# The first layer's runs in another order, value buffers for each kind of attention, and rounded fp32 transposes

## The diff under test

- The first layer's runs go self 0, 1, 2, cross 0, self 3, cross 1, 2, 3, where they went self 0 to 3, cross 0 to 3.
- The values have a buffer pair for self and one for cross attention. A head has 9 columns, 8 of values and one of ones; a product still reads 32 columns, of which 23 are the next heads'. GpSimd clears them once at the start, and not again between the two kinds.
- The transposes of the first layer's maxima and outputs and of all layer norms read their data and the identity as rounded fp32 (F32R) in place of fp32. The identity's rounded copy is made at the start.
- The placing of the output jobs follows the job before, over runs too.

```diff
-RUNS = [(a, q) for a in range(2) for q in range(NQ)] + [(2, 0), (2, 1), (3, 0), (2, 2), (3, 1), (3, 2), (2, 3), (3, 3)]
+RUNS = [(0, 0), (0, 1), (0, 2), (1, 0), (0, 3), (1, 1), (1, 2), (1, 3)] + [(2, 0), (2, 1), (3, 0), (2, 2), (3, 1), (3, 2), (2, 3), (3, 3)]
...
+        joined = 0
...
-            place(max(first + 1, old + 7), ("v", r, 0), step)
+            v_old = t0[RUNS.index((a, q - 2))] + steps0(RUNS.index((a, q - 2))) + 7 if q >= 2 else 0
+            place(max(first + 1, v_old), ("v", r, 0), step)
...
-            at = 0
+
+            at = joined
             for g4 in range(4):
-                at = place(t0[r] + gs * (g4 + 1) + 4, ("ot", r, g4), *late)
+                at = place(max(at + 1, t0[r] + gs * (g4 + 1) + 4), ("ot", r, g4), *late)
             at = place(at + 2, ("back", r), *late)
-            at = place(at + 2, ("y", r), *late)
+            at = joined = place(at + 2, ("y", r), *late)
...
-        v0 = sb("v0", [128, 2, 4, H, 32])
+        V0 = 9 * H + 24
+        v0 = {0: sb("v0_own", [128, 2, 4, V0]), 1: sb("v0_ctx", [128, 2, 2, V0])}
...
+        xn, xn_r = [at(name, [128, QT, D], REGION - 2048, dt) for name, dt in (("xn", F32), ("xn_r", F32R))]
+        o_ext, o_ext_r = [at(name, [128, S], REGION - 4096, dt) for name, dt in (("o_ext", F32), ("o_ext_r", F32R))]
+        o_q, o_q_r = [at(name, [128, QT, D], REGION - 6144, dt) for name, dt in (("o_q", F32), ("o_q_r", F32R))]
+        neg_parts, neg_parts_r = [at(name, [128, 2, QT, 2, 2, 2], REGION - 6400, dt)
+                                  for name, dt in (("neg_parts", F32), ("neg_parts_r", F32R))]
+        ident_r = at("ident_r", [128, 128], REGION - 6912, F32R)
...
-                    pool.memset(v0[:], 0.0).then_inc(v0_ready, 1)
-                    pool.wait_ge(v0_ready, 1)
-                    pool.memset(v0[:, :, :, :, 8:9], 1.0).then_inc(v0_ready, 1)
+                    for layer in (0, 1):
+                        pool.memset(v0[layer][:], 0.0).then_inc(v0_ready, 1)
+                    pool.wait_ge(v0_ready, 2)
+                    pool.memset(v0[0][:, :, :, 8:9 * H:9], 1.0).then_inc(v0_ready, 1)
+
+                    pool.memset(v0[1][:, :, 0, 8:9 * H:9], 1.0).then_inc(v0_ready, 1)
+                    pool.memset(v0[1][0:SK - 128, :, 1, 8:9 * H:9], 1.0).then_inc(v0_ready, 1)
...
-                for r in (2, 3):
-                    if g == T0[r] + steps0(r) + 5:
-
-                        wait_values0(pool, r)
-                        pool.memset(v0[:, r % 2, 1], 0.0).then_inc(v0_cleared, 1)
-                        pool.wait_ge(v0_cleared, 2 * r - 3)
-                        pool.memset(v0[0:SK - 128, r % 2, 1, :, 8:9], 1.0).then_inc(v0_cleared, 1)
...
-                    last = pe.transpose(ps_g[:, 128 * t:128 * t + 128], xn[:, t, :], ident[:])
+                    last = pe.transpose(ps_g[:, 128 * t:128 * t + 128].bitcast(F32R), xn_r[:, t, :], ident_r[:])
...
-                        last = pe.transpose(ps_g[0:8, 128 * t:128 * t + 128],
-                                            neg_parts[:, n % 2, t].rearrange("q e l p -> q (e l p)"), ident[:])
+                        last = pe.transpose(ps_g[0:8, 128 * t:128 * t + 128].bitcast(F32R),
+                                            neg_parts_r[:, n % 2, t].rearrange("q e l p -> q (e l p)"), ident_r[:])
...
-                    last = pe.matmul(ps_o[32 * j:32 * j + 32, cols], v0[:, r % 2, kt, 4 * g4 + j, :],
+                    col = 9 * (4 * g4 + j)
+                    last = pe.matmul(ps_o[32 * j:32 * j + 32, cols], v0[a][:, q % 2, kt, col:col + 32],
...
-                        if r >= NQ:
-                            pe.wait_ge(v0_cleared, 2 * (r % 2) + 2)
...
+                    if q >= 2:
+
+                        wait_values0(dve, RUNS.index((a, q - 2)))
...
+            dve.wait_ge(ident_done, 4)
+            dve.tensor_copy(ident_r[:], ident[:]).then_inc(ident_done, 1)
```

More of the change, by code:

```diff
@@ L406, in build @@
         c_t = sb("c_t", [C, NQ, 256])
-        xn = sb("xn", [128, QT, D])
         stats = sb("stats", [128, QT, 6])
@@ L425, in build @@
         neg0 = sb("neg0", [128, 2, QT, 2, 2])
-        neg_parts = sb("neg_parts", [128, 2, QT, 2, 2, 2])
-        o_ext = sb("o_ext", [128, S])
         inverse = sb("inverse", [128, QT, 4])
-        o_q = sb("o_q", [128, QT, D])
+        xn, xn_r = [at(name, [128, QT, D], REGION - 2048, dt) for name, dt in (("xn", F32), ("xn_r", F32R))]
[4 more added lines that the diff above has]
+        ident_r = at("ident_r", [128, 128], REGION - 6912, F32R)
         o_back = o_q[:].rearrange("q t n -> q (t n)")
@@ L453, in build @@
         p_r = at("p_r", [128, NP, 2, S], REGION + 4 * S * (4 + NV + NO), F32R)
-        ident_r = at("ident_r", [128, 128], REGION + 4 * S * (4 + NV + NO + 2 * NP), F32R)
         ps_a = psum("ps_a", [128, 4, 512])
@@ L466, in build @@
         ident_done = sem("ident_done")
-        ident_r_done = sem("ident_r_done")
         rows_cleared = [sem("rows_cleared0"), sem("rows_cleared1")]
@@ L470, in build @@
         v0_ready = sem("v0_ready")
-        v0_cleared = sem("v0_cleared")
         scale_done = sem("scale_done")
@@ L758, in product @@
                     for t in range(QT):
-                        last = pe.transpose(ps_g[:, 128 * t:128 * t + 128], o_ext[:, 128 * t:128 * t + 128], ident[:])
+                        last = pe.transpose(ps_g[:, 128 * t:128 * t + 128].bitcast(F32R),
+                                            o_ext_r[:, 128 * t:128 * t + 128], ident_r[:])
                 elif kind == "back":
@@ L764, in product @@
                     for t in range(QT):
-                        last = pe.transpose(ps_g[:, 128 * t:128 * t + 128], o_q[:, t, :], ident[:])
+                        last = pe.transpose(ps_g[:, 128 * t:128 * t + 128].bitcast(F32R), o_q_r[:, t, :], ident_r[:])
                 elif kind == "y" and job[1] >= FIRST_1:
@@ L843, in values0 @@
                 cols = slice(256 * half, 256 * half + 256)
+                a, q = RUNS[r]
                 for j in range(4):
-                    last = pe.matmul(ps_o[32 * j:32 * j + 32, cols], v0[:, r % 2, kt, 4 * g4 + j, :],
+                    col = 9 * (4 * g4 + j)
+                    last = pe.matmul(ps_o[32 * j:32 * j + 32, cols], v0[a][:, q % 2, kt, col:col + 32],
                                      p_t[:, n % NPT, j, cols], start=kt == 0 and half == 0,
@@ L871, in prob_transposes @@
             def prob_transposes(r, n):
-                if n == 0:
-                    pe.wait_ge(ident_r_done, 1)
                 pe.wait_ge(probs_ready, n + 1)
@@ L911, in values @@
                     last.then_inc(o_filled, 1)
-            pe.wait_ge(ident_done, 4)
+            pe.wait_ge(ident_done, 5)
             pe.wait_ge(w_loaded[0], 16)
@@ L917, in _ @@
                 wait_weights(pe, g)
-                if g == S0[2]:
+                if g == S0[1] + 4:
                     pe.wait_ge(scale_done, 4)
@@ L1146, in take, with heads @@
                     if r == 0:
-                        dve.wait_ge(v0_ready, 2)
-                    if r >= 2:
-                        wait_values0(dve, r - 2)
+                        dve.wait_ge(v0_ready, 5)
+                    if q >= 2:
+                        wait_values0(dve, RUNS.index((a, q - 2)))
                     bias = W(f"bv{a}").rearrange("k (h d) -> k h d", d=8)
+                    def heads(rows, kt):
+                        return v0[a][0:rows, q % 2, kt, 0:9 * H].rearrange("k (h d) -> k h d", d=9)[:, :, 0:8]
                     if own:
                         return dve.tensor_tensor(
-                            v0[:, r % 2, :, :, 0:8], bank.rearrange("k (t h d) -> k t h d", t=4, d=8),
+                            v0[a][:, q % 2, :, 0:9 * H].rearrange("k t (h d) -> k t h d", d=9)[:, :, :, 0:8],
+                            bank.rearrange("k (t h d) -> k t h d", t=4, d=8),
                             bias[:, None].to_broadcast([128, 4, H, 8]), ALU.add).then_inc(taken["dve"], 1)
[L1156 to L1163, removed]
+                    for kt, (_, kn) in enumerate(KT[own]):
+                        last = dve.tensor_tensor(
+                            heads(kn, kt), bank[0:kn, 128 * kt:128 * kt + 128].rearrange("k (h d) -> k h d", d=8),
+                            bias[0:kn], ALU.add)
+                    return last.then_inc(taken["dve"], 1)
                 wait_hi(dve, job)
@@ L1266, in _ @@
                     dve.tensor_scalar(W("bq1"), W("bq1"), HD[0] ** -0.5, None, ALU.mult).then_inc(scale_done, 1)
-                if g == START[FIRST_1] + 1:
-                    wait_exponents(dve, FIRST_1 - 1)
-                    dve.tensor_copy(ident_r[:], ident[:]).then_inc(ident_r_done, 1)
                 if copy_at(g):
```

## What the kernel has to compute

```python
def _mha(q_in, kv_in, wq, bq, wk, bk, wv, bv, wo, bo):   # first layer
    q = (q_in @ wq.T + bq).reshape(b, -1, HEADS, HD).transpose(0, 2, 1, 3)
    k = (kv_in @ wk.T + bk).reshape(b, -1, HEADS, HD).transpose(0, 2, 1, 3)
    v = (kv_in @ wv.T + bv).reshape(b, -1, HEADS, HD).transpose(0, 2, 1, 3)
    scores = jnp.einsum('bhqd,bhkd->bhqk', q, k) * HD ** (-0.5)
    p = jax.nn.softmax(scores, axis=-1)
    o = jnp.einsum('bhqk,bhkd->bhqd', p, v)
    o = o.transpose(0, 2, 1, 3).reshape(b, -1, WIDTH)
    return o @ wo.T + bo
h = _layernorm(x, ln1_g, ln1_b)
x = x + _mha(h, h, sa_wq, ...)
h = _layernorm(x, ln2_g, ln2_b)
x = x + _mha(h, context, ca_wq, ...)
h = _layernorm(x, ln3_g, ln3_b)
x = x + jax.nn.gelu(h @ mlp_w1.T + mlp_b1, approximate=False) @ mlp_w2.T + mlp_b2
```

## The kernel as it stood

| | |
|---|---|
| median of 3 runs | 1342.34 us (1339.14 to 1342.62) |
| the profiled execution's own time | 1338.88 us |
| its span | 1337.1 us |
| TensorE busy | 1214.0 us (91%) |
| VectorE busy | 869.4 us (65%) |
| ScalarE busy | 819.1 us (61%) |
| GpSimd busy | 106.1 us (8%) |
| chain that ended last, by engine | PE 74%, DVE 9%, ACT 8%, issue 3%, DMA 3% |

### One profiled run, no edit

One profiled execution on the slowest core, in us unless ns is written; L12 is line 12 of the kernel. 1 busy time (PEld: TensorE's weight loads), 2 busy tenths in 40 slices (PEclk: granted clock), 3 DMA queues, 4 the chain that ended last, 5 costly groups with the idle time before them and its releaser, 6 DMA issues.

```text
span 1337.1 us, 21181 instructions
## 1 busy us (share of the span) xinstructions
PE 1214.0 (91%) x7792; PEld 612.3 (46%) x7792; DVE 869.4 (65%) x1797; ACT 819.1 (61%) x1800; POOL 106.1 (8%) x169
## 2 busy tenths in 40 slices
PE   2799999988888989999999999899989999997996
PEld 1344434444444344445445655344655445344544
DVE  3788889845554458675776786566757856562673
ACT  1167677765565667676677675757646655752561
POOL 5110101111111101000000000000000000000000
PEclk9999999988988999999999999999999999999799
DMA  5403040233200000000000000000000000000000
GB/s 119 95 2 79 22 100 15 65 80 71 42 6 2 2 1 1 1 1 1 1 1 1 1 1 1 1 9 1 1 1 1 0 9 0 1 9 0 1 1 8
DMA packets 14413, 25.29 MB, mean 19 GB/s; under 512 B 2280, under 2 KB 6376, under 8 KB 13800
## 3 DMA queue, kind: packets, MB, share of 16 engines
q1 hardware_dynamic: 12840, 22.12, 7.5%
q0 software_dynamic: 1472, 1.82, 0.5%
HBM read 7.85 MB, written 1.05 MB: 7 GB/s over the span
## 4 chain that ended last, share of the span: by engine, by line
PE 74%; DVE 9%; ACT 8%; issue 3%; DMA 3%; SPq 1%; POOL 0%; ACTq 0%; DVEq 0%; POOLq 0%
PE ps_a L867 13%; PE ps_o L908 13%; PE ps_g L699 9%; PE ps_b L882 7%; PE ps_g L771 5%; PE ps_o L845 5%; PE ps_g L707 4%; PE ps_g L788 4%; PE ps_b L891 3%; PE ps_b L808 3%; PE ps_g L713 3%; PE ps_a L825 2%; ACT p_t L965 2%; DVE neg L1214 2%; DMA q<-few_rows 2%
## 5 line engine op out<-in xcount | busy, mean ns | idle before, releaser
L965 ACT ACTIVATE p_t<-ps_a 128x512 f32<-128x512 f32 (+1 forms) x384 | 207.8, 594 | 122.1 <-PE ps_a L825 118.9
L1225 DVE TENSOR_REDUCE neg_max<-ps_a 128x2 f32<-128x1024 f32 (+1 forms) x192 | 207.0, 1078 | 34.6 <-PE ps_a L867 33.4
L1008 ACT ACTIVATE p_t<-ps_b 128x512 f32<-128x512 f32 x256 | 139.0, 597 | 144.1 <-PE ps_b L882 143.0
L908 PE MATMUL ps_o<-p_t,v 128*64 128x512 f32 x768 | 206.4, 617 | 2.7 <-DVE o_t L1278 2.7
L867 PE MATMUL ps_a<-k,q 64*128 64x512 f32 (+1 forms) x1024 | 201.1, 492 | 1.2 <-ACT p L988 0.7
L988 ACT ACTIVATE p<-ps_a,neg_max 128x512 f32<-128x512 f32 x256 | 173.9, 690 | 7.7 <-DVE neg_max L1225 7.6
L882 PEld LDWEIGHTS ps_b<-ident_r,p_r 128*128 128x128 f32 x1024 | 95.3, 141 | 98.7 <-issue 70.8
L845 PE MATMUL ps_o<-p_t,v 128*32 128x256 f32 x1536 | 127.6, 406 | 7.3 <-issue 6.5
L699 PE MATMUL ps_g<-h_t,w 128*128 128x512 f32 x216 | 125.7, 665 | 6.1 <-ACT h_t L1043 3.3
L867 PEld LDWEIGHTS ps_a<-k,q 64*128 64x128 f32 x1024 | 77.5, 192 | 105.5 <-issue 76.0
L1214 DVE TENSOR_REDUCE neg<-ps_b 128x1 f32<-128x512 f32 x171 | 112.5, 685 | 20.0 <-PE ps_b L808 19.2
(11 more groups left out here) (100 smaller groups left out, 1531.7 us busy)
## 6 DMA issues: line engine op xcount, KB each, us to landing
q<-q_parts SPq DMA_DIRECT2D x32, 256.0 KB
k<-k_parts SPq DMA_DIRECT2D x16, 256.0 KB, 6.5
w<-wimg_dram SPq DMA_DIRECT2D x2, 1088.0 KB, 8.4
w<-wimg_dram SPq DMA_DIRECT2D x2, 1024.0 KB, 9.2
k<-k_parts SPq DMA_DIRECT2D x16, 77.0 KB, 4.8
xs<-x_dram POOLq DMA_DIRECT2D x4, 256.0 KB, 4.0
out_dram<-xs SPq DMA_DIRECT2D x4, 256.0 KB, 2.2
w<-wimg_dram SPq DMA_DIRECT2D x1, 836.0 KB, 6.5
```

The costliest lines, as they stand in the source:

```text
L908: last = pe.matmul(ps_o[row:row + 64, :], v1[:, at % NV, kt, row:row + 64], p_t[:, 2 * (at % 2) + e, kt, :], start=kt == 0, stop=kt == til ...
L965: act.activation(p_t[0:kn, m % NPT, 2 * pp + e, :], ps_a[0:kn, n % 3, :], ACT.Exp).then_inc(exp0_done[e], 1)
L1008: act.activation(p_t[:, 2 * (at % 2) + half, :, cols], ps_b[:, half, :].rearrange("k (n q) -> k n q", n=4), ACT.Copy).then_inc(pt_copied, 1)
L1225: dve.tensor_reduce(neg_max[:, n % NR, :, 0:tu], ps_a[:, banks, 0:tu * nk].rearrange("q e (t k) -> q e t k", t=tu), AX.X, ALU.max, negate= ...
```

## A guess before measuring

TensorE was taken to set the pace in the first layer, though it waits in the cross-attention stretches. Transposes 13, order 4 and nine-column values 1 sum to 18 us off 1342, so 1324 us, range 1308 to 1341.

## On the chip

Change in run time: +0.85%.

The changed kernel takes 1350.68 us (median of 5 runs, 1347.15 to 1357.4) against 1341.91 us (median of 5 runs, 1336.64 to 1342.62) before: a ratio of 1.0085 with a 95% interval of 1.0049 to 1.0122. It is slower, by under 1%. The ratio is not the quotient of the medians, which is 1.0065; the means of the five runs are 1351.98 and 1340.53 us.

What follows compares the result with a forecast made beforehand.

Steps and rivals of the forecast that it cites:

- The order and its clock: First layer: cross 0 between self 2 and self 3 avoids buffer and DMA waits before cross runs; 4 us net gain.
- some four steps of delay: First layer: self 3 needs eight steps of maxima before its exponents, while cross 0 covers only 16 steps.
- The MLP of the first sequence: First layer: with the new order this MLP comes earlier, into self 3; no separate size given.
- Twelve to fourteen us: Rounded transposes: 96 jobs at 0.22 us less TensorE time, 21 us, of which 12 to 14 us show.
- The start: Nine-column values leave products 32 columns wide and only shorten the clearing on GpSimd: about 1 us gain.
- The slower case: Self 3's transfers leave TensorE waiting behind a short cross run, transposes give half: 1342 + 17 - 11 = 1348 us; slower 0.10.
- The sum: Whole kernel: 13 + 4 + 1 = 18 us off 1342, so 1324 us.

## Afterwards

### Why the prediction was wrong

The main cause of the measured outcome is the order of the runs. With the old order put back and all else as changed the kernel took 1336.2 us instead of 1350.68 (ratios to the kernel before of 0.9959 and 1.0085, whose intervals do not meet), so the order costs 14.5 us and outweighs all that the change gains. It costs this because self 3 uses the query and key buffers of self 2, and the short cross 0 between the two is too short to hide the refilling.

- **The order and its clock were to bring 4 us net.** This is the step that failed: the order cost 14.5 us. The prediction had seen that self 3 needs eight steps of maxima, that cross 0 covers only 16 steps, and that the transfers wait for self 2's buffers. But it reckoned some four steps of delay and counted on the heavy maxima of self 3 to fill cross 0's time. They cannot, for two reasons. All engines walk the steps in one order, so while the keys of self 3 are on their way (they land at 242.6 us), cross 0's exponents stand too: TensorE stops for 4.0 us and is busy 11.22 of the 17 us from 226 to 243. And self 3's exponents come 16 steps after the start of its maxima, because those maxima still have to be transposed and moved into the queries; this leaves six steps, 12.9 us, without exponents, in which VectorE's maxima run almost without pause (11.65 us) and ScalarE has 2.67 us of work. With self 3's transfers left out the kernel took 1342.47 us, 8.2 us less; with its work also placed five steps earlier, which closes the empty steps, the ratio to the kernel before went from 1.0016 to 0.9931, about 11 us. So both halves of the buffer's turn-round count, the transfers and the empty steps. Together they are more than the 14.5 us of the order, and no cost of the heavier maxima themselves shows. The DMA engines also had less to do in these two kernels, and what that gave was not measured apart.
- **The MLP of the first sequence was to come earlier and fill self 3.** It came earlier (its norm at step 148, not 180) and made self 3's exponents 69.5 us long; moved back, these took 48.8 us, the later cross runs grew, and the ratio was 1.0115 against 1.0085, with intervals that overlap. So no gain or loss from it is shown.
- **Twelve to fourteen us were to come from the rounded transposes.** The mechanism was right, the size too large. The prediction took 0.22 us off a job of four transposes, by halving the 0.72 us that a row of eight rounded ones holds TensorE; but four in a row hold it 0.47 us, not 0.36, against 0.58 on fp32. By these rows a rounded transpose costs 0.09 us in a row of eight and 0.12 in a row of four, so half of the longer row was too little. TensorE's busy time in the four groups fell by 15.7 us (65.0 to 49.3), not 21. With the transposes back on fp32 the kernel took 8.2 us more by the medians and 6 by the ratios.
- **The start was only to gain, about 1 us from the shorter clearing on GpSimd.** The sum has no term for the new first instruction of VectorE, the rounded copy of the identity. It waits for GpSimd's identity until 5.35 us, ahead of the clearing of the first buffers, and the first scores came at 39.7 us instead of 34.5. With the copy behind the clearings the kernel took 1345.15 us, 5.5 us less.
- **The slower case.** The prediction named the transfers behind a short cross run as its likeliest way to a slower kernel, at 1348 us and with a chance of 0.10. The mechanism is the one found; that the time lies so near 1350.68 us is in part luck. It took 17 us for the order, 11 for the transposes and nothing for the start, where 14.5, 8.2 and 5.5 were measured. Its 2.2 us a step, from 140 us over 64 steps, was also misread: from self 1's first exponents (120.8 us) to self 2's (176.7) 32 steps pass, 1.75 us each, so that stretch holds some 80 steps. The six empty steps then took 2.15 us each.
- **The sum.** Late start +5.5, order +14.5, transposes -8.2 give +11.8 us; measured are +8.8. Each of the three was measured from the changed kernel, one at a time; the remaining 3 us can be the nine-column values and the placing of the output jobs, which no run isolated, the way in which the three act on each other, and the spread of the medians (by the means the kernel is 11.4 us slower); the runs do not separate these. In the old order the changed kernel is 5.7 us faster than the one before with 5.5 us of late start in it, so transposes and values together would be worth some 11 us there, as an estimate.

On "Perfetto Trace Analysis", in Optimization Strategy, the Trainium skill states that where the most-contended engine changes over time, interleaving these regimes may improve the time. In this case no run shows a gain from it: with two buffer pairs in turn the interleaved order has a ratio of 1.0085 to the kernel before and the old order 0.9959; without self 3's transfers and their lead time the interleaved order has 0.9931, and its interval overlaps that of the old order.

### What to carry to other kernels

Before a short piece of work is put between two long ones, look at what the short one has to hide: with two buffers in turn, the piece behind it can load only when the piece ahead of it has ended, so the short one alone must cover transfers and lead time. Where all engines walk a common timetable, count its steps first: 466 against 472, six more steps, told of a good part of the loss. And whatever is added at the start of an engine's order must not wait for another engine ahead of work that the critical path needs.

### What the runs showed of the hardware

TensorE's granted clock fell behind each hole. In the changed kernel it was down three times between 226 and 290 us: behind the stop of 4.0 us that ended at 242.8, behind a stretch from 250 to 258 in which TensorE was busy 6.51 of 8 us, and behind the six empty steps.

```profile
243.00:250.00 7.00, 7.00 (x44) 3.39 (x48) 3.88 (x7) 4.25 (x8) 0.00 (x0) 0.61 0.10 36
250.00:258.00 8.00, 6.51 (x55) 2.71 (x53) 7.52 (x23) 4.82 (x10) 1.33 (x2) 1.00 0.00 0
258.00:266.50 8.50, 8.20 (x46) 3.05 (x44) 4.41 (x9) 4.07 (x7) 1.42 (x3) 0.60 0.01 2
279.50:290.00 10.50, 10.47 (x50) 5.70 (x50) 6.07 (x14) 5.62 (x11) 0.58 (x1) 0.52 0.11 40
```

(Columns: start:end, length, the busy us of PE, PEld, DVE, ACT and POOL with their instructions, clock, DMA share, GB/s.) 0.52 is almost wholly the lower of the clock's two levels, 1.2 and 2.4 GHz. Over 226 to 320 us the mean was 0.85, against 0.93 in the kernel before, where it fell later, to 0.61 from 300 to 310 us. With self 3's transfers left out and its work five steps earlier it stayed at 1.00 until 280 us. So part of what the holes cost was paid in the slower products behind them; no run prices the clock apart from the waiting. Between runs of one kernel the time goes with the mean clock too: the ten runs with the old order put back go from 1345.47 us at 0.957 to 1330.07 us at 0.973, about 1 us for each 0.001.

A small transfer was slow beside large ones. The first maxima of self 3, 16 KB, took 6.66 us from their issue at 272.83 us to the release of the exponents, in a stretch where the DMA engines were busy 0.80 of the time with queries and keys of the next run and with weights. The same transfer of the maxima took 1.9 us in the stretch from 150 to 170 us, where the DMA share was 0.01. The maxima are issued from GpSimd, the others from SyncE. The Trainium skill states on "DMA: Bandwidth & Descriptors", in Issuing engines are not separate DMA queues, that transfers of all issuing engines end on the same 16 DMA engines and interleave; the trace agrees, with 6.66 us against 1.9.

The rounding copy of the 128x128 identity on VectorE took 0.95 us at 5.35 us and 0.16 us at 10.62 us. Beside the first, GpSimd was clearing another tile from 5.27 to 6.22 us, almost the same 0.95 us; whether that made it so long, no run shows.
